# Two-layer graph network on 8 cores: the second half of a weight matrix on another queue, and three tiles of products ahead of it

## The chip, the cores and the metric

The kernel runs on the eight cores of one Trainium2 chip. Each core computes one graph of the batch on its own; the cores exchange nothing. The time is the device time of the slowest core in microseconds, and the median of several runs is compared.

## What is computed

For each of 8 graphs with 1024 nodes and 256 features:

```python
deg = sum(adj, -1); agg = (adj @ x) / max(deg, 1e-6)
x = layernorm(x + relu(concat([x, agg]) @ W.T))          # W: 256 x 512
Ah = adj + I; dh = rsqrt(sum(Ah, -1)); An = dh * Ah * dh.T
x = layernorm(x + relu(An @ x @ kernel + bias))
```

All data are float32. The first layer is computed as y = x W2, with the aggregation of y behind it, so the product of x with both halves of W's columns stands at the start of everything.

## The kernel before

The nodes are 8 tiles of 128. Each float32 matrix is split into a rounded part (hi) and the rest (lo), and each product is the sum of three matmuls: hi with hi, hi with lo, lo with hi. The features are the contracted dimension of the first product and come in two halves of 128 (index f = 0, 1), so W lies in the on-chip memory as `w_raw[:, f]`, 128 x 512 for each f (256 KB), and a tile of x is kept transposed as `xt_raw[:, t]`, 128 x 2 x 128 (128 KB, both halves f together). One tile needs 6 matmuls of 512 columns, three with the first half of W and three with the second; 8 tiles need 48. They go to eight PSUM banks, one per tile.

**Queues.** SP issues all loads in one row: W's first half, tiles 0 and 1 of xT, W's second half, tiles 2 and 3, then two pairs of tiles, then the eight 512 KB slices of adj with x between them, the second layer's weights and the bias (`load_w`, `load_xt`, `load_adj`). Each load has its own semaphore.

**Rounding.** ACT rounds one half of W's columns (`round_w2`) and the tiles of xT (`round_xt`, from tile 1 on), DVE rounds the other half of W's columns (`round_w1`) and tile 0, and DVE computes all the lo parts (`lower_xt`, `lower_w`). The order on each engine is the order in which the code is written. Later in the head ACT copies finished products out of PSUM (`read_y`), DVE takes their lo part (`lower_y`), and both split the slices of adj (`round_adj`, `lower_adj`).

**PE.** It runs 18 matmuls on a constant (`keep_busy`), then `first_products`: the three matmuls of tile 0 and of tile 1 with W's first half, and then, after a wait for the second half, the other three of both. The remaining tiles follow with six matmuls each; a loop over `XT_GROUPS` does tiles 2 to 7. Then come eight aggregations (24 matmuls each, `aggregate`), the gather and the projections of the second layer. The order of PE's work is fixed by hand. The three matmuls of a tile wait for `xt_hi_act`, `xt_lo_done`, `w1_hi_done`, `w2_hi_done` and `w_lo_done`.

Of the kernel before, what the change touches and what calls it, by code (L numbers as in the profile page):

```python
# [18 lines left out]
XT_GROUPS = ((0, 1), (1, 2), (2, 3), (3, 4), (4, 6), (6, 8))  # L19
# [9 lines left out]
def gnn_two_layers(nc, adjT, x, xT_first, xT_pairs, w, k, bias, out, out_last):  # L29
# [7 lines left out]
    with ctx:  # L37
        def sb(name, shape, dt=F32, align=32):
            return ctx.enter_context(nc.sbuf_tensor(name, shape, dt, align_bytes=align))

        def sem(name):
            return ctx.enter_context(nc.semaphore(name))
# [10 lines left out]
        xt_hi = sb("xt_hi", [P, T, FT, P], F32R, LINE)  # L53
        xt_lo = sb("xt_lo", [P, T, FT, P], F32R, LINE)

        w_raw = sb("w_raw", [P, FT, 2 * F])
        w_hi = sb("w_hi", [P, FT, 2 * F], F32R)
        w_lo = sb("w_lo", [P, FT, 2 * F], F32R)
# [41 lines left out]
        w_loaded = [sem(f"w_loaded{f}") for f in range(FT)]  # L100
# [8 lines left out]
        xt_hi_dve, xt_hi_act, xt_lo_done = sem("xt_hi_dve"), sem("xt_hi_act"), sem("xt_lo_done")  # L109
        y_done, y_lo_done, xw1_out = sem("y_done"), sem("y_lo_done"), sem("xw1_out")  # L110
# [26 lines left out]
        def cols(t):  # L137
            return slice(t * P, (t + 1) * P)
# [19 lines left out]
        @block.sync  # L158
        def _(sp):
            def load_xt(g):  # L160
                t0, t1 = XT_GROUPS[g]
                source = xT_first[g] if g < SINGLE else xT_pairs[g - SINGLE]
                sp.dma_start(xt_raw[:, t0:t1], source).then_inc(xt_loaded[g], 16)  # L163

            def load_adj(t):
                sp.dma_start(raw[:, t], adjT[t]).then_inc(adj_loaded[t], 16)

            def load_x(h):
                sp.dma_start(x_sb[:, h * TH:(h + 1) * TH], x[h]).then_inc(x_loaded[h], 16)

            def load_w(f):
                sp.dma_start(w_raw[:, f], w[f]).then_inc(w_loaded[f], 16)  # L172

            load_w(0)
            load_xt(0)
            load_xt(1)
            load_w(1)
            for g in range(2, len(XT_GROUPS)):
                load_xt(g)
            for t in range(TH):  # L180
                load_adj(t)
            load_x(0)
            for t in range(TH, T):
                load_adj(t)
            load_x(1)
            sp.dma_start(k_raw[:], k).then_inc(k_loaded, 16)
            sp.dma_start(bias_sb[:], bias).then_inc(bias_loaded, 16)
            for t in range(T):
                sp.wait_ge(diag_done, t + 1)
                sp.wait_ge(agg_done, t + 1)  # L190
                sp.dma_start(a_hi[:, t, cols(t)].bitcast(F32),
                             diag_hi[:, t].bitcast(F32)).then_inc(diag_placed[t], 16)
                sp.dma_start(a_lo[:, t, cols(t)].bitcast(F32),
                             diag_lo[:, t].bitcast(F32)).then_inc(diag_placed[t], 16)
            for q in range(T // 2 - 1):

                sp.wait_ge(out_ready, 2 * q + 2)
                sp.dma_start(out[q], x1[:, 2 * q:2 * q + 2]).then_inc(out_stored, 16)

            for scaled, t in ((last_scaled_dve, T - 1), (last_scaled_act, T - 2)):  # L200
                sp.wait_ge(scaled, 1)
                sp.dma_start(out_last[t - (T - 2)], x1[:, t]).then_inc(out_stored, 16)
            sp.wait_ge(out_stored, 16 * (T // 2 + 1))
# [20 lines left out]
        def _(act):  # L224
            def copy(o, i):
                return nc.scalar.activation(o, i, ACT.Copy)  # L226

            def round_xt(g):
                t0, t1 = XT_GROUPS[g]
                act.wait_ge(xt_loaded[g], 16)  # L230
                copy(xt_hi[:, t0:t1], xt_raw[:, t0:t1]).then_inc(xt_hi_act, 1)

            def read_y(t):

                act.wait_ge(y_done, t + 1)
                copy(y_hi[:, t, 0:F], banks[:, t, 0:F])
                copy(x1[:, t], banks[:, t, F:2 * F]).then_inc(xw1_out, 1)
# [49 lines left out]
            def norm1(q):  # L287
                act.wait_ge(nb1_done, q + 1)
                for t in (2 * q, 2 * q + 1):
                    nc.scalar.activation(x1[:, t], x1[:, t], ACT.Identity, scale=rstd1[:, t:t + 1],  # L290
                                         bias=nb1[:, t:t + 1]).then_inc(out_ready, 1)

            nc.scalar.preload_act_table(ACT.Abs_reciprocal_sqrt)
            def round_w2(f):
                act.wait_ge(w_loaded[f], 16)
                copy(w_hi[:, f, 0:F], w_raw[:, f, 0:F]).then_inc(w2_hi_done, 1)

            round_w2(0)
            round_xt(1)
            round_w2(1)  # L300
            for g in range(2, len(XT_GROUPS)):
                round_xt(g)
                if g >= SINGLE:
                    read_y(g - SINGLE)
# [40 lines left out]
        def _(dve):  # L345
            def minus(o, a, hi):
                return nc.vector.tensor_tensor(o, a, hi.bitcast(F32), ALU.subtract)  # L347

            def lower_xt(g):
                t0, t1 = XT_GROUPS[g]  # L350
                minus(xt_lo[:, t0:t1], xt_raw[:, t0:t1], xt_hi[:, t0:t1]).then_inc(xt_lo_done, 1)

            def round_w1(f):
                dve.wait_ge(w_loaded[f], 16)
                nc.vector.tensor_copy(w_hi[:, f, F:2 * F], w_raw[:, f, F:2 * F]).then_inc(w1_hi_done, 1)

            def lower_w(f):
                dve.wait_ge(w2_hi_done, f + 1)
                dve.wait_ge(w1_hi_done, f + 1)
                minus(w_lo[:, f], w_raw[:, f], w_hi[:, f]).then_inc(w_lo_done, 1)  # L360

            def lower_y(t):

                dve.wait_ge(xw1_out, t + 1)
                minus(y_lo[:, t], banks[:, t, 0:F], y_hi[:, t, 0:F]).then_inc(y_lo_done, 1)
# [160 lines left out]
            dve.wait_ge(xt_hi_dve, 1)  # L526
            lower_xt(0)
            lower_w(0)
            dve.wait_ge(xt_hi_act, 1)
            lower_xt(1)  # L530
            round_w1(1)
            lower_w(1)
            for g in range(2, len(XT_GROUPS)):
                dve.wait_ge(xt_hi_act, g)
                lower_xt(g)
                if g >= SINGLE:
                    lower_y(g - SINGLE)
# [73 lines left out]
        def _(pe):  # L611
            def mm(o, stationary, moving, start=False, stop=False):
                return nc.tensor.matmul(o, stationary, moving, start=start, stop=stop)  # L613
# [14 lines left out]
            def first_products():  # L628

                def part(t, f, left, right, last=False):  # L630
                    return mm(banks[:, t], left[:, t, f], right[:, f], start=f == 0 and left is xt_hi and right is w_hi,
                              stop=last)

                pe.wait_ge(w2_hi_done, 1)
                pe.wait_ge(w1_hi_done, 1)
                pe.wait_ge(xt_hi_dve, 1)
                part(0, 0, xt_hi, w_hi)
                pe.wait_ge(xt_lo_done, 1)
                part(0, 0, xt_lo, w_hi)
                pe.wait_ge(w_lo_done, 1)  # L640
                part(0, 0, xt_hi, w_lo)
                pe.wait_ge(xt_hi_act, 1)
                part(1, 0, xt_hi, w_hi)
                part(1, 0, xt_hi, w_lo)
                pe.wait_ge(xt_lo_done, 2)
                part(1, 0, xt_lo, w_hi)
                pe.wait_ge(w2_hi_done, 2)
                pe.wait_ge(w1_hi_done, 2)
                part(0, 1, xt_hi, w_hi)
                part(0, 1, xt_lo, w_hi)  # L650
                part(1, 1, xt_hi, w_hi)
                part(1, 1, xt_lo, w_hi)
                pe.wait_ge(w_lo_done, 2)
                part(0, 1, xt_hi, w_lo, True).then_inc(y_done, 1)
                part(1, 1, xt_hi, w_lo, True).then_inc(y_done, 1)

            def aggregate(t):
                pe.wait_ge(adj_hi_done, t + 1)
# [36 lines left out]
            pe.wait_ge(warm_ready, 1)  # L695
            keep_busy(WARM)
            first_products()
            for g, (t0, t1) in enumerate(XT_GROUPS):
                for t in range(max(t0, 2), t1):
                    pe.wait_ge(xt_lo_done, g + 1)  # L700
                    for f in range(FT):
                        mm(banks[:, t], xt_hi[:, t, f], w_hi[:, f], start=f == 0)
                        mm(banks[:, t], xt_hi[:, t, f], w_lo[:, f])
                        last = mm(banks[:, t], xt_lo[:, t, f], w_hi[:, f], stop=f == FT - 1)
                    last.then_inc(y_done, 1)
# [83 lines left out]
```

## Time and profile before

| | us |
|---|---|
| Median of 3 runs (77.1 to 77.44) | 77.34 |
| The profiled execution | 77.57 |
| Its span, on the slowest core (core 3) | 75.7 |
| Spans of the eight cores | 74.1 to 75.7 |
| PE busy in the span | 67.8 (90%) |
| DVE, ACT, POOL busy | 53.3, 34.6, 16.8 |

The span goes from the first to the last instruction of a core, and the time has 1.87 us around it. PE is the busy engine; its busy share is near full from 9 us to 70 us. The views used below are the spans of the cores, the chain of waits (the work that ended last, followed back from the end), the timeline (instructions in order of time, with the idle time of the engine ahead of each and what ended it in square brackets) and the windows (busy time and transfer rate in given stretches).

### The profile page before, as it was taken

How to read it: one execution, taken by the hardware profiler on the slowest of the kernel's cores; microseconds unless marked ns; L12 is line 12 of the kernel's file. 1: busy time of each engine (PE TensorE's matmuls, PEld its weight loads, DVE VectorE, ACT ScalarE, POOL GpSimd, SP SyncE). 2: the span in 40 equal slices, each digit the busy share in tenths (PEclk: the TensorE clock that was granted, in tenths of full speed). 3: DMA queues.
4: the chain of work that ended last, by engine and by line, in shares of the span. 5: the costliest groups of instructions: out<-in, count | busy, mean ns of one | idle time of the engine just before them, and what ended most of it. 6: DMA issues, size and time to landing. Idle time of an engine off the chain costs nothing.

```text
span 75.7 us, 1297 instructions; the slowest of 8 cores (74.1 to 75.7 us)
## 1 busy us (share of the span) xinstructions
PE 67.8 (90%) x452; PEld 62.9 (83%) x452; DVE 53.3 (70%) x164; ACT 34.6 (46%) x75; POOL 16.8 (22%) x31
## 2 busy tenths in 40 slices
PE   3999499999999999999999999999999999999000
PEld 3996388888999999999999888878999999999000
DVE  1081578399799999998992998901559973595950
ACT  6040577998975542702817215004101192717750
POOL 3000005769999998000000000000000000000000
PEclk9999999999999999999999999999999999999955
DMA  0957999999999832202202200000000003030303
GB/s 2 264 90 184 322 331 325 342 320 359 312 331 369 310 98 67 69 6 75 69 3 69 64 5 0 0 0 0 0 9 0 4 16 122 0 139 0 139 0 139
DMA packets 5909, 9.37 MB, mean 124 GB/s; under 512 B 656, under 2 KB 3600, under 8 KB 5904
## 3 DMA queue, kind: packets, MB, share of 16 engines
q1 hardware_dynamic: 5904, 9.31, 38.7%
q8 instruction: 3, 0.05, 0.3%
q14 instruction: 2, 0.02, 0.1%
HBM read 7.21 MB, written 1.05 MB: 109 GB/s over the span
## 4 chain that ended last, share of the span: by engine, by line
PE 81%; DMA 8%; DVE 3%; SPq 2%; ACT 1%; issue 1%; DVEq 0%; ACTq 0%
PE banks L613 81%; DMA w_raw<-w 8%; DVE x L453 1%; SPq L163 1%; ACT x L341 1%; DVE stats L463 1%; ACT w_hi L226 1%; SPq L172 0%; DVE rs_corr L510 0%; DVE moments L467 0%; DVE rs_value L473 0%; DVE rstd L514 0%; DVE shift L500 0%; DVE x L503 0%; DVEq L508 0%
## 5 line engine op out<-in xcount | busy, mean ns | idle before, releaser
L613 PE MATMUL banks<-y_hi,adj_hi 128*128 128x258 f32 x64 | 18.1, 283 | 0.0
L613 PE MATMUL banks<-y_hi,adj_lo 128*128 128x258 f32 x64 | 18.0, 281 | 0.0
L613 PE MATMUL banks<-y_lo,adj_hi 128*128 128x256 f32 x64 | 18.0, 281 | 0.0
L613 PE MATMUL banks<-adj_hi,x1s_hi 128*128 128x256 f32 (+1 forms) x48 | 15.3, 319 | 0.0
L613 PE MATMUL banks<-adj_hi,x1s_lo 128*128 128x256 f32 (+1 forms) x48 | 15.3, 319 | 0.0
L613 PE MATMUL banks<-adj_lo,x1s_hi 128*128 128x256 f32 (+1 forms) x48 | 15.3, 319 | 0.0
L613 PEld LDWEIGHTS banks<-y_lo,adj_hi 128*128 128x128 f32 x64 | 12.1, 189 | 0.0
L613 PEld LDWEIGHTS banks<-y_hi,adj_hi 128*128 128x128 f32 x64 | 12.1, 189 | 0.0
L613 PEld LDWEIGHTS banks<-y_hi,adj_lo 128*128 128x128 f32 x64 | 12.1, 189 | 0.0
L347 DVE TENSOR_TENSOR adj_lo<-adj_raw,adj_hi 128x1024 fp32r<-128x1024 f32 x8 | 10.6, 1341 | 1.0 <-ACT adj_hi L226 1.0
L613 PEld LDWEIGHTS banks<-adj_lo,x1s_hi 128*128 128x128 f32 x48 | 9.0, 188 | 0.7
L613 PEld LDWEIGHTS banks<-adj_hi,x1s_hi 128*128 128x128 f32 x48 | 9.0, 188 | 0.7
L613 PEld LDWEIGHTS banks<-adj_hi,x1s_lo 128*128 128x128 f32 x48 | 9.0, 188 | 0.7
L226 ACT ACTIVATE adj_hi<-adj_raw 128x1024 fp32r<-128x1024 f32 x8 | 8.4, 1070 | 1.5 <-DMA adj_raw<-adjT 1.5
L216 POOL TENSOR_TENSOR adj_diag<-adj_raw,ident 128x128 f32<-128x128 f32 x8 | 6.2, 773 | 11.5 <-DMA adj_raw<-adjT 11.5
L613 PE MATMUL banks<-w_hi,xt_hi 128*128 128x512 f32 x16 | 6.8, 426 | 1.1 <-ACT w_hi L226 1.1
L613 PE MATMUL banks<-w_hi,xt_lo 128*128 128x512 f32 x16 | 6.5, 405 | 0.0
L613 PE MATMUL banks<-w_lo,xt_hi 128*128 128x512 f32 x16 | 6.5, 414 | 0.0
L253 ACT ACTIVATE x<-x,neg_mean_rstd,rs_inverse 128x256 f32<-128x256 f32 x7 | 3.9, 596 | 5.6 <-DVE neg_mean_rstd L412 5.6
L220 POOL TENSOR_TENSOR adj_diag_lo<-adj_diag,adj_diag_hi 128x128 fp32r<-128x128 f32 x8 | 5.9, 734 | 0.6
L347 DVE TENSOR_TENSOR gath_lo<-banks,gath_hi 128x256 fp32r<-128x256 f32 (+1 forms) x6 | 3.0, 510 | 4.1 <-ACT gath_hi L226 3.9
L226 ACT ACTIVATE gath_hi<-banks 128x256 fp32r<-128x256 f32 (+1 forms) x6 | 2.6, 449 | 6.8 <-PE banks L613 6.7
(75 smaller groups left out, 114.3 us busy)
## 6 DMA issues: line engine op xcount, KB each, us to landing
adj_raw<-adjT SPq DMA_DIRECT2D x8, 512.0 KB, 11.5
x_sb<-x SPq DMA_DIRECT2D x2, 512.0 KB, 14.1
out<-x SPq DMA_DIRECT2D x3, 256.0 KB, 2.0
w_raw<-w SPq DMA_DIRECT2D x2, 256.0 KB, 4.7
xt_raw<-xT_first SPq DMA_DIRECT2D x4, 128.0 KB, 4.6
xt_raw<-xT_pairs SPq DMA_DIRECT2D x2, 256.0 KB, 6.4
adj_hi<-adj_diag_hi SPq DMA_DIRECT2D x8, 64.0 KB, 1.8
adj_lo<-adj_diag_lo SPq DMA_DIRECT2D x8, 64.0 KB, 1.9
```

The source lines that it names most:

```text
L163: sp.dma_start(xt_raw[:, t0:t1], source).then_inc(xt_loaded[g], 16)
L216: nc.gpsimd.tensor_tensor(diag[:, t], raw[:, t, t], ident[:], ALU.add).then_inc(diag_sum, 1)
L220: nc.gpsimd.tensor_tensor(diag_lo[:, t], diag[:, t], diag_hi[:, t].bitcast(F32), ALU.subtract).then_inc(diag_done, 1)
L226: return nc.scalar.activation(o, i, ACT.Copy)
L253: nc.scalar.activation(x1[:, t], x1[:, t], ACT.Identity, scale=inv[:, t, 1:2], bias=nb[:, t:t + 1]).then_inc(x1_done, 1)
L341: nc.scalar.activation(x1[:, T - 2], x1[:, T - 2], ACT.Copy, scale=rstd1[:, T - 2:T - 1]).then_inc(last_scaled_act, 1)
L347: return nc.vector.tensor_tensor(o, a, hi.bitcast(F32), ALU.subtract)
L453: nc.vector.scalar_tensor_tensor(x1[:, t], proj1_bank(t), inv[:, t, 0:1], x1[:, t], ALU.mult, ALU.max).then_inc(resid1_done, 1)
L463: nc.vector.bn_stats(stats1[:, t], x1[:, t]).then_inc(stats1_done, 1)
L613: return nc.tensor.matmul(o, stationary, moving, start=start, stop=stop)
```

## The change

W's second half is no longer issued by SP, but by ACT, as ACT's first instruction, ahead of its load of the activation table. On SP the third tile of xT moves up into the place behind tile 1. ACT rounds tile 2 of xT ahead of the second half of W, DVE takes tile 2's lo part ahead of its work on the second half, and PE does the three matmuls with W's first half for tiles 0, 1 and 2, and then the three with its second half for these tiles. The loop behind begins at tile 3.

```diff
             load_w(0)
             load_xt(0)
             load_xt(1)
-            load_w(1)
-            for g in range(2, len(XT_GROUPS)):
+            load_xt(2)
+            for g in range(3, len(XT_GROUPS)):
                 load_xt(g)
...
+            act.dma_start(w_raw[:, 1], w[1]).then_inc(w_loaded[1], 16)
             nc.scalar.preload_act_table(ACT.Abs_reciprocal_sqrt)
...
             round_xt(1)
+            round_xt(2)
             round_w2(1)
-            for g in range(2, len(XT_GROUPS)):
+            for g in range(3, len(XT_GROUPS)):
...
-            dve.wait_ge(xt_hi_act, 1)
-            lower_xt(1)
+            for g in (1, 2):
+                dve.wait_ge(xt_hi_act, g)
+                lower_xt(g)
             round_w1(1)
             lower_w(1)
...
-                pe.wait_ge(xt_hi_act, 1)
-                part(1, 0, xt_hi, w_hi)
-                part(1, 0, xt_hi, w_lo)
-                pe.wait_ge(xt_lo_done, 2)
-                part(1, 0, xt_lo, w_hi)
+                for t in (1, 2):
+                    pe.wait_ge(xt_hi_act, t)
+                    part(t, 0, xt_hi, w_hi)
+                    part(t, 0, xt_hi, w_lo)
+                    pe.wait_ge(xt_lo_done, t + 1)
+                    part(t, 0, xt_lo, w_hi)
                 pe.wait_ge(w2_hi_done, 2)
                 pe.wait_ge(w1_hi_done, 2)
-                part(0, 1, xt_hi, w_hi)
-                part(0, 1, xt_lo, w_hi)
-                part(1, 1, xt_hi, w_hi)
-                part(1, 1, xt_lo, w_hi)
+                for t in range(3):
+                    part(t, 1, xt_hi, w_hi)
+                    part(t, 1, xt_lo, w_hi)
                 pe.wait_ge(w_lo_done, 2)
-                part(0, 1, xt_hi, w_lo, True).then_inc(y_done, 1)
-                part(1, 1, xt_hi, w_lo, True).then_inc(y_done, 1)
+                for t in range(3):
+                    part(t, 1, xt_hi, w_lo, True).then_inc(y_done, 1)
```

PE, from the first product of tile 1 to the first product of the tile behind the group; the names in brackets are the semaphores that a matmul waits for. Before:

```order
L613 MATMUL banks<-w_hi,xt_hi 128x512 [waits xt_hi_act]
L613 MATMUL banks<-w_lo,xt_hi 128x512
L613 MATMUL banks<-w_hi,xt_lo 128x512 [waits xt_lo_done]
L613 MATMUL banks<-w_hi,xt_hi 128x512 [waits w1_hi_done,w2_hi_done]
L613 MATMUL banks<-w_hi,xt_lo 128x512
L613 MATMUL banks<-w_hi,xt_hi 128x512
L613 MATMUL banks<-w_hi,xt_lo 128x512
L613 MATMUL banks<-w_lo,xt_hi 128x512 [waits w_lo_done]
L613 MATMUL banks<-w_lo,xt_hi 128x512
L613 MATMUL banks<-w_hi,xt_hi 128x512 [waits xt_lo_done]
```

The same place now:

```order
L616 MATMUL banks<-w_hi,xt_lo 128x512 [waits xt_lo_done]
L616 MATMUL banks<-w_hi,xt_hi 128x512 [waits xt_hi_act]
L616 MATMUL banks<-w_lo,xt_hi 128x512
L616 MATMUL banks<-w_hi,xt_lo 128x512 [waits xt_lo_done]
L616 MATMUL banks<-w_hi,xt_hi 128x512 [waits w1_hi_done,w2_hi_done]
L616 MATMUL banks<-w_hi,xt_lo 128x512
L616 MATMUL banks<-w_hi,xt_hi 128x512
L616 MATMUL banks<-w_hi,xt_lo 128x512
L616 MATMUL banks<-w_hi,xt_hi 128x512
L616 MATMUL banks<-w_hi,xt_lo 128x512
L616 MATMUL banks<-w_lo,xt_hi 128x512 [waits w_lo_done]
L616 MATMUL banks<-w_lo,xt_hi 128x512 x2
```

Three matmuls of tile 2 now stand ahead of the wait for the second half of W, and behind it nine instead of six.

DVE, from tile 0's rounding to the work behind W's second half. Before:

```order
L347 TENSOR_TENSOR xt_lo<-xt_raw,xt_hi 128x256
L347 TENSOR_TENSOR w_lo<-w_raw,w_hi 128x512
L347 TENSOR_TENSOR xt_lo<-xt_raw,xt_hi 128x256
L355 CAST w_hi<-w_raw 128x256
L347 TENSOR_TENSOR w_lo<-w_raw,w_hi 128x512
L347 TENSOR_TENSOR xt_lo<-xt_raw,xt_hi 128x256 x2
```

The same place now:

```order
L349 TENSOR_TENSOR xt_lo<-xt_raw,xt_hi 128x256
L349 TENSOR_TENSOR w_lo<-w_raw,w_hi 128x512
L349 TENSOR_TENSOR xt_lo<-xt_raw,xt_hi 128x256 x2
L357 CAST w_hi<-w_raw 128x256
L349 TENSOR_TENSOR w_lo<-w_raw,w_hi 128x512
L349 TENSOR_TENSOR xt_lo<-xt_raw,xt_hi 128x256
```

Tile 2's lo part stands ahead of the cast of W's second half, which waits behind it.

## Rows read from the trace of the kernel before

**Rows 1.** Spans of the cores: span, mean granted TensorE clock.

```profile
core 2: 74.1 us, clock 0.996
core 3: 75.7 us, clock 0.976
core 5: 75.2 us, clock 0.988
```

**Rows 2.** Chain of waits, core 3: start us, duration us, what.

```profile
2.10 6.18 DMA w_raw<-w
...
8.31 0.42 ACT w_hi L226
...
8.78 61.20 PE banks L613 x427
```

**Rows 3.** Timeline of PE, core 3: start us, duration us, engine, line, operation.

```profile
1.19 4.21 PE L613 MATMUL banks<-warm 128*128 128x256 f32 x18 [1.19 <-DVE warm L521]
5.20 0.63 PE L613 MATMUL banks<-w_hi,xt_hi 128*128 128x512 f32 x1
...
6.48 0.63 PE L613 MATMUL banks<-w_hi,xt_hi 128*128 128x512 f32 x1
...
7.28 0.40 PE L613 MATMUL banks<-w_hi,xt_lo 128*128 128x512 f32 x1
8.78 0.50 PE L613 MATMUL banks<-w_hi,xt_hi 128*128 128x512 f32 x1 [1.10 <-ACT w_hi L226]
...
9.35 0.40 PE L613 MATMUL banks<-w_hi,xt_hi 128*128 128x512 f32 x1
...
18.43 0.28 PE L613 MATMUL banks<-y_hi,adj_hi 128*128 128x258 f32 x1
18.55 0.28 PE L613 MATMUL banks<-y_lo,adj_hi 128*128 128x256 f32 x1
```

**Rows 4.** Timeline of ACT and DVE, core 3, the head.

```profile
0.74 1.28 ACT L293 ACT_TABLE_LOAD   x1 [0.74 <-PEq L777]
...
4.05 0.42 ACT L226 ACTIVATE w_hi<-w_raw 128x256 fp32r<-128x256 f32 x1 [2.03 <-DMA w_raw<-w]
...
4.58 0.43 DVE L347 TENSOR_TENSOR xt_lo<-xt_raw,xt_hi 128x256 fp32r<-128x256 f32 x1
...
8.31 0.30 DVE L355 CAST w_hi<-w_raw 128x256 fp32r<-128x256 f32 x1 [2.37 <-DMA w_raw<-w]
...
8.64 0.74 ACT L226 ACTIVATE xt_hi<-xt_raw 128x256 fp32r<-128x256 f32 x2
```

**Rows 5.** Timeline of SP's DMA issues, core 3: start us, duration us, what.

```profile
0.74 0.37 SPq L172 DMA_DIRECT2D w_raw<-w  x1
...
2.10 0.43 SPq L172 DMA_DIRECT2D w_raw<-w  x1
```

**Rows 6.** Windows, core 3: length, engines' busy us, granted clock, DMA share, GB/s.

```profile
4.00:4.50 0.50, 0.50 (x4) 0.50 (x4) 0.45 (x2) 0.42 (x1) 0.00 (x0) 1.00 0.11 33
4.50:5.50 1.00, 1.00 (x6) 1.00 (x5) 0.97 (x3) 0.42 (x1) 0.00 (x0) 1.00 0.71 107
...
7.50:9.50 2.00, 0.90 (x4) 0.64 (x4) 1.04 (x3) 1.07 (x3) 0.00 (x0) 1.00 1.06 324
0.00:4.00 4.00, 2.81 (x13) 2.81 (x14) 0.28 (x2) 1.28 (x1) 0.75 (x7) 1.00 0.47 129
0.00:7.00 7.00, 5.81 (x23) 5.39 (x24) 2.14 (x7) 2.12 (x3) 0.75 (x7) 1.00 0.56 129
```

**Rows 7.** Chain of waits, core 5.

```profile
2.57 5.76 DMA xt_raw<-xT_first
```

**Rows 8.** Timeline of PE, core 5.

```profile
17.60 0.28 PE L613 MATMUL banks<-y_hi,adj_hi 128*128 128x258 f32 x1
```

**Rows 9.** Timeline of ACT, core 1.

```profile
8.54 0.74 ACT L226 ACTIVATE xt_hi<-xt_raw 128x256 fp32r<-128x256 f32 x2 [0.29 <-DMA xt_raw<-xT_first]
```

**Rows 10.** Timeline of DVE, core 3, around the first aggregation.

```profile
14.84 1.31 DVE L347 TENSOR_TENSOR adj_lo<-adj_raw,adj_hi 128x1024 fp32r<-128x1024 f32 x1 [0.52 <-ACT adj_hi L226]
...
19.00 0.75 DVE L347 TENSOR_TENSOR y_lo<-banks,y_hi 128x256 fp32r<-128x256 f32 x2
```

**Rows 11.** Windows, core 5.

```profile
0.00:6.30 6.30, 4.82 (x21) 4.35 (x21) 1.90 (x6) 2.12 (x3) 0.74 (x7) 1.00 0.61 147
```

More of the change, by code:

```diff
@@ L528, in _ @@
             lower_w(0)
-            dve.wait_ge(xt_hi_act, 1)
-            lower_xt(1)
+            for g in (1, 2):
+                dve.wait_ge(xt_hi_act, g)
+                lower_xt(g)
             round_w1(1)
             lower_w(1)
-            for g in range(2, len(XT_GROUPS)):
+            for g in range(3, len(XT_GROUPS)):
                 dve.wait_ge(xt_hi_act, g)
@@ L698, in _ @@
             for g, (t0, t1) in enumerate(XT_GROUPS):
-                for t in range(max(t0, 2), t1):
+                for t in range(max(t0, 3), t1):
                     pe.wait_ge(xt_lo_done, g + 1)
```

## The prediction, made before the changed kernel ran

> **What bounds the kernel now.** Read the spans of the cores first [rows 1]: core 3 is the slowest with 75.7 us, the fastest, core 2, has 74.1. Then the chain of waits of core 3 [rows 2]: W's second half (below: W1; the first half is W0) is issued at 2.10 us, takes 6.18 us to land at 8.28, is rounded by ACT in 0.42 us, and from 8.78 to 69.97 us PE works without a gap. So everything between W1's landing and the last projection is matmul time, and a change of the head can move the end only through the moment from which PE is never late again. The PE rows [rows 3] show that moment: the last warm-up matmul gives way to the first product at 5.20, six products with W0 run until about 7.5, PE waits 1.10 us for W1, and the remaining 42 products run from 8.78 until the first aggregation matmul at 18.43. That is 10.14 us after W1 landed.
>
> Two paces are in these rows. From 5.20 to 6.48 a product of 512 columns starts every 0.427 us, which is 1.2 GHz; from 9.35 to 18.43 forty products take 9.08 us, 0.227 us each, near 2.4 GHz. PE had been busy with warm-up matmuls since 1.19 when the pace rose at about 7.0 [rows 3], and the column of the granted clock reads 1.00 in either stretch [rows 6].
>
> The other cores say that W1 is not the only late transfer. On core 5 the chain starts with the third tile of xT (xt2), which lands at 8.33, after W1; its aggregation starts at 17.60 [rows 7, 8]. On core 1 too ACT sits idle until 8.54 for a tile of xT [rows 9].
>
> **The change, part by part.** *Order on PE.* No matmul is added or removed: 48 products stay. Nine instead of six need W0 alone, so 39 instead of 42 come after W1. Three products at 0.227 us are 0.68 us that move ahead of W1, into a wait of 1.10 us on core 3.
>
> *The new waits.* PE now waits for xt2 ahead of the second half, where it waited for W1 only. Behind xt2's landing at L stand ACT's rounding (0.42), DVE's xt_lo (0.43) and then, because the second cast of W stands behind that xt_lo on DVE, the cast of 0.30 [rows 4]; with the hand-overs seen there W1's halves are ready at L + 1.2. PE then has 39 products, 39 x 0.227 + 0.11 for the first one after a wait = 8.96 us. So where xt2 is last, the aggregation starts at L + 10.15. Before, it was 10.14 after W1's landing. **The change therefore gains, on core 3, what xt2 will land earlier than W1 landed before**, until PE is never blocked. That floor is 5.20 + (7.51 - 5.20) for six products + 42 x 0.227 = 17.04, a gain of 1.39 us.
>
> *ACT's issue.* One DMA issue stands ahead of ACT's table load; the same issue costs SP 0.37 to 0.43 us [rows 5]. ACT's load took 0.74 to 2.02 and its first work came at 4.05 [rows 4], so 2 us of idle time hide it; without that cover it would be 0.4 us.
>
> *SP's queue.* The third tile of xT and everything behind it is issued one slot (0.43 us and a hand-over) earlier; W1 itself 2.10 - 0.74 = 1.36 us earlier [rows 5].
>
> *What the transfers make of it.* This is the unknown term. W0 and W1 are 262 KB each, xt0 to xt3 131 KB each. On core 3 by 4.00 us 129 GB/s x 4.00 = 516 KB had moved: W0, xt0 and xt1. Then the DMA engines stood nearly idle, 0.11 busy and 33 GB/s from 4.00 to 4.50, 107 GB/s in the next microsecond, although W1 had been issued at 2.10 [rows 5]; 324 GB/s came only after 7.5 [rows 6]. In the new order xt2 needs W0, W1 and three tiles: 917 KB, a mark that the old curve passes just after 7.0 us (129 x 7.0 = 903 KB), with a landing a microsecond or more later (on core 3 no later than 8.64, where ACT takes up xt2 without waiting; 8.54 on core 1, 8.33 on core 5 [rows 4, 7, 9]).
> Bound above: the same curve, L = 8.3 to 8.6. Bound below: no dip, 324 GB/s from 4.00 on; the missing 401 KB take 1.24 us, 5.25, plus 1.1 to 1.5 us to the landing: L = 6.3 to 6.8. I take 7.3, between them: with W1 in flight from the start the engines have work in the idle stretch, but nothing shows that they would run at full rate there.
> On these rows the engines stand idle with work issued. The Trainium skill, in DMA: Bandwidth & Descriptors, section Issuing engines are not separate DMA queues, says that a second issuing engine saves only the time to initiate, since all run on the same 16 engines; by that, the upper bound would hold.
>
> *W0 and the start.* W0 no longer has the engines to itself. On core 3 W0 and xt0 were rounded before 4.58, when DVE began xt_lo, and PE took them only at 5.20, when the warm-up ended [rows 3, 4]: 0.62 us of slack. Sharing with W1's 262 KB costs up to 262 / 324 = 0.81 us at the rate of a full stretch [rows 6], so the start moves by 0 to 0.2; if the dip is not filled, xt0 (655 KB) comes at about 6.3 and the start moves by a microsecond, but then xt2 is later still and decides. I take 5.2 to 5.6; 0.4 us at the slow pace costs 0.2 us, since the later products are fast.
>
> *Behind the head.* DVE's adj_lo for the first aggregation was done at 16.15 [rows 10], ahead of even the floor of 17.04, and the last y_lo at 19.75 [rows 10], where the aggregation reaches that tile 21 matmuls after its start, at 0.12 us each [rows 3], 18.43 + 2.52 = 20.95. These 1.2 us shrink by what the adj tiles, which do not land earlier with PE, hold up ACT and DVE; I keep half of it.
>
> **The sum.** With L = 7.3 the aggregation starts at 17.45; from there to the span's end it is 75.7 - 18.43 = 57.27 us on core 3 and 75.2 - 17.60 = 57.6 on core 5. The slowest core ends at 74.7 to 75.05; I take 74.9, 0.8 us less than 75.7. The profiled execution took 77.57 us, 1.87 more than its span, and the median of the runs is 0.23 below it: 74.9 + 1.87 - 0.23 = **76.5 us**.
>
> **Rivals.** *A, PE is never blocked.* For it speaks the idle stretch. Then the start and the pace decide: 17.04 + 57.27 = 74.3 on core 3, 74.6 on a core with core 5's tail and core 3's slow start, so 75.9 to 76.2 us.
> *B, the same byte curve.* Then xt2 lands as before, 8.33 on core 5, and the aggregation starts at 8.33 + 10.15 = 18.48 where it was 17.60 [rows 7, 8]. Core 5 becomes the slowest: 75.2 + 0.88 = 76.1, or 77.7 us; core 3 with L = 8.3 stays at 75.7, so 77.3 to 77.7. It has for it that core 5 had moved 147 x 6.30 = 926 KB by 6.30 [rows 11], the mark for xt2, and xt2 was not there until 8.33 all the same.
> *C, slower: the first transfers stand in each other's way.* W1 shares the engines with W0 from 2 us on, so xt0, xt1 and xt2 wait behind both halves. By the Trainium skill (same page, section Queues, rings and completion order) an engine alternates between the queues it has work for. If the slow stretch belongs to W1 and now begins with it, the mark is passed at 6.6 to 7.1, hardly before that of core 3, and if the lag from the mark to the landing is everywhere the 2.0 us of core 5 (8.33 - 6.30), xt2 comes at 8.6 to 9.1: aggregation 18.75 to 19.25, span 76.0 to 76.9 by the two tails, so 77.7 to 78.5 us. It decides where xt2 lands after 8.5 us on any core.
> *D, W1 does not come earlier from ACT's queue.* If it landed as before, at 8.28, the reordering alone would save three products, 0.68 us on core 3, and nothing on core 5: 75.2 span, 76.9 us.
>
> **Numbers.** Forecast 0.40, A 0.25, B 0.20, C 0.12, D 0.03. A difference of 0.5%, 0.39 us, is about what a measurement of this kernel can tell from none: faster is below 76.95, slower above 77.73. Faster: A and nearly all of the forecast, 0.63; slower: C and a third of B, 0.18; the same: the rest, 0.19. The range goes from a tenth below A's lower end, 75.8, to B's upper end, 77.8; C and a little of A lie outside, 0.15.
>
> **What would show it.** Right: W1 lands before 7 us, PE's wait ahead of the second half is under 0.5 us and is for xt2 (or its xt_lo), the DMA rate between 4 and 5.5 us is above 200 GB/s, the aggregation starts at 17.0 to 17.7 on all cores, and the rest of the span stays 57.2 to 57.6 us. Wrong: a first product well after 5.6 us; a wait of a microsecond for xt2; the same dip in the rate; or PE waits inside the first aggregation.

## The result: 2.7% slower, and the profile after

| | before | after |
|---|---|---|
| Median of 5 runs, us | 77.34 (77.1 to 77.9) | 79.45 (79.14 to 80.05) |
| Ratio, 95% interval | | 1.0272 (1.0224 to 1.032) |
| The profiled execution, us | 77.57 | 80.05 |
| Its slowest core and span, us | core 3, 75.7 | core 5, 78.2 |

The prediction was 76.5 us, faster, with a range of 75.8 to 77.8. The kernel became slower, and the time is outside the range. (As a rule the ratios here leave out executions more than 1.5% above the fastest of their kernel and those in which half of the chip was slower; where that bears on a reading, it is said there.)

The spans of the cores after [rows 1]. Before they were 74.1 to 75.7; now some cores gain and others lose, core 5 most with 3 us:

```profile
core 3: 74.5 us, clock 0.978
core 4: 75.1 us, clock 0.983
core 5: 78.2 us, clock 0.971
core 7: 77.4 us, clock 0.975
```

The chain of waits of core 5 after [rows 2, 7], start, duration, what:

```profile
0.74 0.38 SPq L172
...
1.17 6.20 DMA xt_raw<-xT_first
7.39 0.30 DVE xt_hi L527
...
8.06 0.70 DVE w_lo L349
8.80 63.64 PE banks L616 x431
```

The chain no longer leads over W1 or xt2. It leads over **xt0**, the first tile, which is issued at 1.17 us and is there only at 7.37. From 8.80 PE is again never late, so everything is decided ahead of the third product.

The timeline of PE on core 5 after [rows 3, 8]:

```profile
1.19 4.21 PE L616 MATMUL banks<-warm 128*128 128x256 f32 x18 [1.19 <-DVE warm L523]
7.83 0.47 PE L616 MATMUL banks<-w_hi,xt_hi 128*128 128x512 f32 x1 [2.43 <-DVE xt_hi L527]
...
8.80 0.80 PE L616 MATMUL banks<-w_lo,xt_hi 128*128 128x512 f32 x1
9.40 0.63 PE L616 MATMUL banks<-w_hi,xt_hi 128*128 128x512 f32 x1
9.82 0.63 PE L616 MATMUL banks<-w_lo,xt_hi 128*128 128x512 f32 x1
...
12.27 0.39 PE L616 MATMUL banks<-w_hi,xt_lo 128*128 128x512 f32 x1
12.49 0.39 PE L616 MATMUL banks<-w_hi,xt_hi 128*128 128x512 f32 x1
...
20.91 0.28 PE L616 MATMUL banks<-y_hi,adj_hi 128*128 128x258 f32 x1
```

Two things cost time here. PE stands idle for 2.43 us between the warm-up and the first product. And then the slow pace is back: products start every 0.427 us from 9.40 on, and only from 12.27 every 0.227. The ten products from 7.83 to 12.27 take 4.44 us. Two of them also wait for the lo parts; on a core that kept the fast pace with a late start (core 7 of b1, below) the first ten take 2.93 us with the same waits, so the pace costs about 1.5 us. The first aggregation starts at 20.91, before at 17.60 [rows 8]; from there to the span's end it is 57.3 us, where it was 57.6.

ACT, DVE and the issues on core 5 after [rows 4, 5]:

```profile
0.73 0.40 ACTq L293 DMA_DIRECT2D w_raw<-w  x1
0.74 0.38 SPq L172 DMA_DIRECT2D w_raw<-w  x1
...
6.99 0.42 ACT L226 ACTIVATE w_hi<-w_raw 128x256 fp32r<-128x256 f32 x1 [4.54 <-DMA w_raw<-w]
...
7.39 0.29 DVE L527 CAST xt_hi<-xt_raw 128x256 fp32r<-128x256 f32 x1
```

W0 and W1 are issued in the same moment. W0, rounded at 3.62 on this core before, is rounded at 6.99. All cores, from the same two views (us):

| core | 0 | 1 | 2 | 3 | 4 | 5 | 6 | 7 |
|---|---|---|---|---|---|---|---|---|
| W0 rounded, before | 3.46 | 3.93 | 3.41 | 4.05 | 3.51 | 3.62 | 3.69 | 4.05 |
| after | 4.44 | 4.90 | 5.94 | 4.32 | 4.57 | 6.99 | 4.47 | 5.32 |
| first product, before | 5.20 | 5.20 | 5.20 | 5.20 | 4.75 | 5.15 | 5.20 | 5.20 |
| after | 6.21 | 6.97 | 6.75 | 5.20 | 5.36 | 7.83 | 5.31 | 6.97 |
| first aggregation, before | 17.47 | 17.95 | 16.90 | 18.43 | 17.46 | 17.60 | 17.51 | 17.85 |
| after | 18.95 | 19.80 | 19.45 | 17.28 | 17.66 | 20.91 | 18.26 | 20.11 |

Cores 3, 4 and 6, whose first product starts by 5.36, have no slow products behind the wait for tile 1. Core 3 gains 1.15 us. The five with a first product after 6 us lose both the start and the pace.

Where did W0's time go? The DMA queues of core 5 after, from 3.0 to 3.5 us and then from 1.5 to 4.0 us (q1 is SP's queue, q10 ACT's; packets, MB, share of the 16 engines' time):

```profile
q10 hardware_dynamic: 39, 0.08, 44.2%
q1 hardware_dynamic: 37, 0.08, 42.8%
...
q10 hardware_dynamic: 111, 0.22, 34.3%
q1 hardware_dynamic: 133, 0.25, 29.5%
```

And before, 1.5 to 4.0 us:

```profile
q1 hardware_dynamic: 420, 0.53, 83.6%
```

By 4 us 0.53 MB of SP's queue had come before: W0, xt0 and xt1. Now it is 0.25 MB, about W0 alone, and the other 0.22 MB are W1's. From 3.0 to 3.5 us the engines serve the two queues in equal shares (39 and 37 packets), and the sum by 4 us (0.47 MB) is no larger than before. That they alternate is what the Trainium skill says in DMA: Bandwidth & Descriptors, section Queues, rings and completion order; the packet counts agree here, and those of a4 below do not.

Two more readings belong to this. On cores 1, 2, 5 and 7 0.47 to 0.52 MB had come by 4 us, and W0 is rounded at 4.90 to 6.99; on cores 0, 3, 4 and 6 it was 0.61 to 0.65 MB, and W0 is rounded at 4.32 to 4.57. So the second queue took W0's bytes on half of the cores and added bytes on the others. And on core 5 the first packets of all came at about 2.4 us, where it was 1.7 before.

The windows of core 5 after [rows 6, 11]: length, busy us of the engines, granted clock, DMA share, GB/s:

```profile
4.00:4.50 0.50, 0.50 (x4) 0.50 (x4) 0.00 (x0) 0.00 (x0) 0.00 (x0) 1.00 0.59 201
4.50:5.50 1.00, 0.90 (x5) 0.60 (x3) 0.00 (x0) 0.00 (x0) 0.00 (x0) 1.00 0.78 213
```

On core 5 the dip was filled as forecast: over 200 GB/s, where this core had 98 from 4.0 to 5.5 us before, and core 3 had shown 33 and 107 [rows 6]. Only core 1 does the same (221 GB/s from 4.0 to 5.5 us); the other six have 131 to 186. Nor had every core a dip like core 3's: before, the eight had 73 to 173 GB/s in this stretch. On core 5 the bytes came too late for the two transfers that PE needs first.

### The profile page after: what moved, and what is told of

Same layout as the page of the kernel before. It is cut to its first block, busy times and chain, and to the rows that moved or that the text cites. A ratio compares the mean times of both kernels' runs of the same rounds, so it can differ in the third digit from the quotient of the medians.

```text
span 78.2 us, 1297 instructions; the slowest of 8 cores (74.5 to 78.2 us)
## 1 busy us (share of the span) xinstructions
PE 68.8 (88%) x452; PEld 63.4 (81%) x452; DVE 52.9 (68%) x164; ACT 34.1 (44%) x75; POOL 16.1 (21%) x31
## 4 chain that ended last, share of the span: by engine, by line
PE 81%; DMA 8%; DVE 4%; issue 1%; ACT 1%; SPq 0%; DVEq 0%; ACTq 0%
PE banks L616 81%; DMA xt_raw<-xT_first 8%; DVE x L455 1%; DVE w_lo L349 1%; ACT x L343 1%; DVE stats L465 1%; SPq L172 0%; DVE rs_corr L512 0%; DVE xt_hi L527 0%; DVE moments L469 0%; DVE rs_value L475 0%; DVE rstd L516 0%; DVE shift L502 0%; DVE xt_lo L349 0%; DVE x L505 0%
## 5 line engine op out<-in xcount | busy, mean ns | idle before, releaser
L616 PEld LDWEIGHTS banks<-w_hi,xt_hi 128*128 128x128 f32 x16 | 3.4, 214 | 3.4 <-ACT w_hi L226 2.7
L616 PE MATMUL banks<-warm 128*128 128x256 f32 x20 | 4.6, 410 | 1.2 <-DVE warm L523 1.2
```

## The experiments

Theory S: the second queue takes turns from W0 and xt0, so PE starts late. Theory O: the order of three tiles itself costs. Theory Q: a second queue costs whenever it is used. Theory P, for the second batch: half of the loss is not PE's idle time (theory I) but the slow pace after it. Diffs are against the changed kernel where nothing else is said.

### a1: W1 back on SP's queue, three tiles ahead kept

```diff
             load_xt(2)
+            load_w(1)
...
-            act.dma_start(w_raw[:, 1], w[1]).then_inc(w_loaded[1], 16)
```

> The order of the three tiles is kept on ACT, DVE and PE, but W's second half goes back to SP, behind the third tile of xT, so nothing is in flight beside W's first half. Theory S (the second half, in flight beside the first, delays the first half and tile 0, PE starts late and its pace stays low): first product at 5.2 us on all cores again, the second half lands at 8.0 to 8.6, aggregation starts at 17.3 to 18.1, 76.7 to 77.4 us. Theory O (the order of the three tiles with its wait for the third one costs the time): as slow as the changed kernel, 78.5 to 80. Theory Q (a second queue costs, whenever it is used): as S.

77.2 us, ratio 0.9983 (0.9946 to 1.0021). W0 is rounded at 3.4 to 3.9, the first product starts at 4.7 to 5.2, the first aggregation at 16.8 to 17.8. The order of three tiles costs nothing, and alone it gains nothing that can be measured. O falls.

### a2: the kernel before, with only W1 moved to ACT's queue

```diff
-            load_w(1)
...
+            act.dma_start(w_raw[:, 1], w[1]).then_inc(w_loaded[1], 16)
             nc.scalar.preload_act_table(ACT.Abs_reciprocal_sqrt)
```

> The order of before on ACT, DVE and PE (two tiles), only W's second half is issued by ACT as its first instruction. Theory S: first products between 5.2 and 7.8 us as in the changed kernel, with the low pace behind them, 78.7 to 80 us. Theory O: no slower than before, 76.5 to 77.4. Theory Q: as S.

79.27 us (median of the three executions in the ratio), ratio 1.0276 (1.0188 to 1.0364): the whole loss. W0 is rounded at 4.2 to 6.2 and the first product starts at 5.2 to 7.0, although W1 is rounded as early as 5.5 to 7.2, where it was 6.8 to 8.3. So W1 did come earlier by the move, and the kernel lost by it.

Not every late core lost the pace as well. Timeline of PE, core 1:

```profile
6.53 0.47 PE L613 MATMUL banks<-w_hi,xt_hi 128*128 128x512 f32 x1 [1.13 <-DVE xt_hi L525]
...
8.07 0.39 PE L613 MATMUL banks<-w_lo,xt_hi 128*128 128x512 f32 x1
```

After 1.13 us of idle time the fast pace is kept, and the first aggregation follows 11.53 us after the first product, at 18.06. On core 2, after 1.64 us, it takes 13.13 us.

### a3: ACT's issue behind the table load

```diff
-            act.dma_start(w_raw[:, 1], w[1]).then_inc(w_loaded[1], 16)
             nc.scalar.preload_act_table(ACT.Abs_reciprocal_sqrt)
+            act.dma_start(w_raw[:, 1], w[1]).then_inc(w_loaded[1], 16)
```

> The changed kernel with ACT's issue of W's second half behind its table load, at about 2.0 us in place of 0.74. Theory S: the first half has most of its bytes by the time the second half's packets start, so it lands within 0.3 us of before, the first product starts at 5.2 to 5.6 us, 76.5 to 77.5 us. Theory O: 79 to 80, as the changed kernel. Theory Q: 78.5 to 80.

79.0 us, ratio 1.0219 (1.0167 to 1.0272). S had expected the loss to go, but the edit did not do what it was meant to. Timeline of ACT, core 1:

```profile
0.74 1.28 ACT L293 ACT_TABLE_LOAD   x1 [0.74 <-PEq L780]
0.77 0.38 ACTq L294 DMA_DIRECT2D w_raw<-w  x1
```

The issue leaves at 0.77 us, while the table is still being loaded; it is as early as in the changed kernel. The run repeats that kernel, then, and tells nothing of a later issue. It does show that the order of these two costs the table load 0.43 us at most (it starts at 1.17 in the changed kernel), which lies in idle time.

### a4: ACT's issue behind its rounding of W0

```diff
-            act.dma_start(w_raw[:, 1], w[1]).then_inc(w_loaded[1], 16)
...
             round_w2(0)
+            act.dma_start(w_raw[:, 1], w[1]).then_inc(w_loaded[1], 16)
```

> The changed kernel with ACT's issue of W's second half behind its rounding of the first half, so only when the first half has landed (about 4.4 us). Theory S: first product at 5.2 us, the second half lands at 7 to 8.5, 76.6 to 77.8 us. Theory O: 79 to 80. Theory Q: 78 to 80, since the second queue then shares with tiles of xT.

84.08 us (six executions, 82.58 to 84.68), ratio 1.0892 (1.0805 to 1.098), which no theory had. W0 is rounded at 3.4 to 3.9 and the first product starts at 4.75 to 5.2, as before the change, so the half of S that concerns W0 holds. But W1 now comes far too late. Chain of waits, core 3:

```profile
3.85 7.37 DMA w_raw<-w
...
11.71 63.30 PE banks L616 x424
```

The DMA queues of core 3, from 6.0 to 7.5 us and from 7.5 to 9.0:

```profile
q1 hardware_dynamic: 184, 0.28, 95.1%
...
q1 hardware_dynamic: 136, 0.27, 66.4%
q10 hardware_dynamic: 89, 0.17, 35.7%
```

Issued at 3.85, W1 moves nothing before 7.5, and only then shares the engines with SP's queue. If the engines always took turns between the two queues, W1's first packets would have come sooner; the runs do not show why they did not. PE waits 3.08 us for it, and its products run at the slow pace behind that wait: from 11.71 to the first aggregation it is 11.75 us on core 3 for 39 products, where the prediction's 8.96 us hold at the fast pace.

### b1: 30 warm-up matmuls

```diff
-WARM = 18
+WARM = 30
```

> The changed kernel with 30 in place of 18 warm-up matmuls, so that PE has no idle time ahead of the first product where that comes late. Theory P (half of the loss is the pace: PE sits idle up to 2.4 us ahead of the first product, and its matmuls of 512 columns then start every 0.43 us for up to nine more, or fall back to that pace): the pace is 0.23 us from about 7 us on, on all cores, and the time falls by 0.6 to 1.5 us against the changed kernel's 79.45, to 78.0 to 78.9. Theory I (only the idle time counts): same or slower than the changed kernel, 79.3 to 80, since the added matmuls can only push products back.

78.28 us, ratio 1.0067 (1.0025 to 1.0109). W0 and xt0 are as late as in the changed kernel (W0 rounded at 4.1 to 6.4), and the first product starts at 6.15 to 7.37. But PE has no long idle time ahead of it. Timeline of PE, core 7:

```profile
1.19 5.86 PE L616 MATMUL banks<-warm 128*128 128x256 f32 x30 [1.19 <-DVE warm L523]
7.22 0.47 PE L616 MATMUL banks<-w_hi,xt_hi 128*128 128x512 f32 x1 [0.17 <-DVE xt_hi L527]
...
8.52 0.40 PE L616 MATMUL banks<-w_hi,xt_hi 128*128 128x512 f32 x1
8.76 0.40 PE L616 MATMUL banks<-w_lo,xt_hi 128*128 128x512 f32 x1
...
18.77 0.28 PE L616 MATMUL banks<-y_hi,adj_hi 128*128 128x258 f32 x1
```

The pace is the fast one from the fourth product on, and the first aggregation follows 11.55 us after the first product, where it was 13.08 on core 5 of the changed kernel. Of its 2.7 points, then, **about 2.0 are the pace** and 0.7 the late start, which the added matmuls make in part themselves: on core 1 tile 0 is rounded by 5.84, and the first product starts at 7.37, when the warm-up ends. The two ratios are from different batches, each against its own executions of the kernel before. The spans say the same: the slowest core of an execution has 75.9 to 76.3 us in all eleven, and 77.2 to 78.2 in the five of the changed kernel. (Four of the eleven have 3.0 to 3.4 us outside that span, the others about 2; this is not explained.) P holds.

The kernel before is not free of late cores either. Of the 13 executions of it beside b1 to b4, six have one or two cores of 76.8 to 78.0 us and are left out of the ratio; b1 has no such core. None of the six was profiled, so that they lose the pace too is not shown.

### b2: the kernel before, with 8 warm-up matmuls

```diff
-WARM = 18
+WARM = 8
```

> The kernel before with 8 in place of 18 warm-up matmuls, nothing else: PE is idle from about 3.0 us to its first product at 4.3 to 4.7, with every transfer as before. Theory P: the products run at one per 0.43 us until later than 7 us on most cores, aggregation starts later than the 16.9 to 18.4 of before on the slowest cores, 77.6 to 79 us. Theory I: the first products come earlier and nothing else changes, 76.8 to 77.5 us.

79.87 us, ratio 1.0281 (1.0223 to 1.0339), with the transfers untouched: W0 is rounded at 3.3 to 4.5. The first product even starts earlier, at 4.3 to 5.1. Timeline of PE, core 0:

```profile
1.19 2.08 PE L613 MATMUL banks<-warm 128*128 128x256 f32 x8 [1.19 <-DVE warm L521]
4.84 0.77 PE L613 MATMUL banks<-w_hi,xt_hi 128*128 128x512 f32 x1 [1.57 <-DVE xt_hi L525]
...
12.38 0.63 PE L613 MATMUL banks<-w_hi,xt_lo 128*128 128x512 f32 x1
12.81 0.63 PE L613 MATMUL banks<-w_hi,xt_hi 128*128 128x512 f32 x1
```

1.57 us of idle time ahead of the first product, and at 12.81 the pace is still 0.427. The pace alone can cost as much as the whole change. Here too it does not on every core: core 6, after 1.07 us of idle time, starts its aggregation at 17.22.

### b3: the kernel before, with the second layer's weights on ACT's queue

```diff
-            sp.dma_start(k_raw[:], k).then_inc(k_loaded, 16)
...
+            act.dma_start(k_raw[:], k).then_inc(k_loaded, 16)
             nc.scalar.preload_act_table(ACT.Abs_reciprocal_sqrt)
```

> The kernel before, with SP's order unchanged but for the second layer's weights (256 KB, not needed before 27 us), which ACT now issues as its first instruction. Theory S (whatever is in flight on a second queue takes turns with W's first half): W's first half lands at 4.3 to 7 us in place of 3.4 to 4.1, and W's second half, still on SP, later too; 79.5 to 81 us. Rival (it is W's second half itself, the same memory or the same tile in two queues): first half at 3.4 to 4.1, 77 to 77.6 us.

80.17 us, ratio 1.0313 (1.0219 to 1.0407). W0 is rounded at 4.1 to 5.8, the first product starts at 5.2 to 6.9. These 256 KB are needed only 50 us later, and they cost as much as W1. What matters is that they come beside W0 and xt0, not what they are.

### b4: W1 on SP's queue, directly behind W0

```diff
             load_w(0)
+            load_w(1)
             load_xt(0)
...
-            act.dma_start(w_raw[:, 1], w[1]).then_inc(w_loaded[1], 16)
```

> The changed kernel with W's second half on SP, right behind its first half and ahead of the tiles of xT: the same bytes ahead of tile 0 as in the changed kernel, but one queue. Theory S as put for turns between queues: W's first half lands at 3.4 to 4.1 us as before, tile 0 at 4.6 to 5.5, first product at 5.2 to 5.9, 77.0 to 78.2 us. Rival B (the bytes ahead of tile 0 are what matters, on whichever queue): W's first half as before, but tile 0 at 4.7 to 7.4 and 79 to 80 us as the changed kernel.

79.1 us, ratio 1.0187 (1.0108 to 1.0265). With one queue W0 is on time again, at 3.46 to 4.23, but xt0 stands behind both halves. Timeline of core 5:

```profile
3.58 0.42 ACT L227 ACTIVATE w_hi<-w_raw 128x256 fp32r<-128x256 f32 x1 [1.56 <-DMA w_raw<-w]
...
6.32 0.29 DVE L527 CAST xt_hi<-xt_raw 128x256 fp32r<-128x256 f32 x1 [2.44 <-DMA xt_raw<-xT_first]
...
6.76 0.76 PE L616 MATMUL banks<-w_hi,xt_hi 128*128 128x512 f32 x1 [1.36 <-DVE xt_hi L527]
```

The second queue is therefore no condition of the loss. 256 KB ahead of xt0 are enough for most of it; the second queue delays W0 in addition.

### b5 and e1: only xt2, 128 KB, on ACT's queue

```diff
-            load_xt(2)
+            load_w(1)
...
-            act.dma_start(w_raw[:, 1], w[1]).then_inc(w_loaded[1], 16)
+            act.dma_start(xt_raw[:, 2:3], xT_first[2]).then_inc(xt_loaded[2], 16)
```

> The order of three tiles, but ACT issues the third tile of xT (128 KB) as its first instruction, and W's second half (256 KB) stays on SP in its old place: half the bytes on the second queue. Theory S (turns with the first queue, by the bytes): W's first half at 3.6 to 5 us, tile 0 at 4.3 to 5.5, between the kernel before and the changed one, and the time with it, 77.5 to 78.9 us. Rival (any second queue costs the whole amount): first half at 4.3 to 7 us, 79.3 to 80.5 us.

One execution counts, the profiled one, 77.02 us: W0 rounded at 3.6 to 4.4, first product at 4.8 to 5.5, first aggregation at 16.9 to 17.9. So the same kernel ran once more:

> The same kernel as b5_xt2_by_act (three tiles ahead, W1 on SP behind them as in a1_sp_order, only the 128 KB of xt2 issued by ACT first), to have its time over several rounds. Theory S+P (bytes that go beside W0 and xt0 delay the first product, and the pace is lost once the first product is late by over half a microsecond): with half the bytes of W1 the first product stays at 4.8 to 5.6 us, so the pace holds, and the kernel is within 0.5% of the kernel before, 76.9 to 77.6 us. Rival Q (a transfer on a second queue costs, whatever its size): 2 to 3% slower, 78.9 to 79.8 us.

Six runs of 76.77 to 77.02 us give a ratio of 0.9934 (0.9907 to 0.9961). Q falls: half the bytes on the second queue do not cost 2%. But three more runs, of 78.05, 78.43 and 79.42 us, are left out of that ratio, and at least the profiled one, 78.05, lost its time as the changed kernel does, on one core. Timeline of core 7 in that run:

```profile
3.73 0.42 ACT L226 ACTIVATE w_hi<-w_raw 128x256 fp32r<-128x256 f32 x1 [1.29 <-DMA w_raw<-w]
...
5.63 0.29 DVE L527 CAST xt_hi<-xt_raw 128x256 fp32r<-128x256 f32 x1 [1.60 <-DMA xt_raw<-xT_first]
...
6.07 0.77 PE L616 MATMUL banks<-w_hi,xt_hi 128*128 128x512 f32 x1 [0.67 <-DVE xt_hi L527]
```

Its span is 76.2 us, while the other seven cores have 74.2 to 74.8. Of 17 runs of the kernel before that stand beside it two have one late core as well (spans of 77.3 and 77.8 in runs of 79.16 and 79.71 us). With these runs put back the means are 77.48 (9 runs) and 77.66 (17 runs), which is no clear gain.

### d1 and d2: W1 behind four tiles, and behind six, on SP's queue

Against a1; PE does the three matmuls with W0 for four (six) tiles ahead of those with W1, and the other engines follow; ACT and DVE take up the first tiles of y only behind the last tile of xT.

```diff
-            load_xt(1)
-            load_xt(2)
+            for g in range(1, 4):
+                load_xt(g)
             load_w(1)
```

(In d2 it is `range(1, 5)`, four single tiles and the first pair.)

> One queue; W's second half on SP behind four tiles of xT, and PE does these four with W's first half, then with its second. By theory S with the pace nothing delays the start: first product at 4.7 to 5.2 us, the second half lands at 8.4 to 9, 36 products after it, aggregation starts at 17.2 to 17.9, 76.5 to 77.3 us, at or a little below the kernel before. Against it: a second half that lands later than 9.3 us, or ACT's and DVE's later work on y and adj, which holds up the first aggregation; then 77.5 to 78.5.

77.32 us, ratio 0.997 (0.9945 to 0.9994), the first aggregation at 16.3 to 17.8.

> As with four tiles, but six (the first pair of tiles too) ahead of W's second half: 18 products before it and 30 after. By theory S with the pace: the second half lands at 9.3 to 10, PE has work until about 9.5, aggregation starts at 16.9 to 17.6 on all cores, 76.0 to 77.0 us. Against it: y comes late and in a burst, so ACT's and DVE's work on y and the first slices of adj ends after PE asks for it, waits inside the first aggregation, 77 to 78.5 us.

78.28 us, ratio 1.0126 (1.0082 to 1.0171), though the first aggregation starts at 17.0 to 18.0, no later than before. Seven of eight cores now wait inside it, 0.2 to 0.4 us. Chain of waits, core 5:

```profile
18.90 1.44 DVE adj_lo L349
20.33 0.34 DVE y_lo L349
...
20.72 49.52 PE banks L616 x367
```

All y tiles are finished late and together, and DVE takes the lo part of one behind a slice of adj. These waits are less than half of the 1 us lost; the rest is not shown. So four tiles do better than six, and the order of the head is worth about 0.3%.

## Why the prediction was wrong

**The step that failed is "W0 and the start".** It took 5.2 to 5.6 us for the first product; it is 5.2 to 7.83, over 6 us on five of eight cores. Two terms of that step were mis-sized.
- *The delay.* Sharing with W1 was priced at up to 262 / 324 = 0.81 us, from the rate of a full stretch. But at the start the engines moved 129 GB/s on average [rows 6], and on the cores that lost most W1's bytes came out of the same 0.5 MB by 4 us. W0 was up to 3.4 us later. Turns explain a part of this: with equal shares W0 has to wait until about 0.52 MB have moved, soon after 4 us on core 5; the time from there to 6.99 is open. That 256 KB ahead of or beside xt0 are the cause, whichever they are, a2, b3 and b4 show.
- *The pace.* The text said that 0.4 us at the slow pace costs 0.2 us, since later products are fast. The slow pace was taken for a leftover of the start, gone at 7 us. On five cores it lasted for many products behind the late first one: on core 5 the first ten products take 4.44 - 2.93 = 1.51 us more than at the fast pace. b1 gives back 2.0 of 2.7 points with 12 more warm-up matmuls, and b2 loses 2.8% with 10 fewer.

**The clause that should have stopped it** was in the same step: if the start moves by a microsecond, "xt2 is later still and decides". It did not. A late start makes PE late for all of its 48 products, and by then everything behind, W1 and xt2, is there.

**What held.** xt2 was there by about 8.1 us at the latest, 0.8 behind the 7.3 taken; on cores 2 and 3 ACT takes it up by 7.1. On core 6 ACT rounds it at 8.08, and 8.08 + 10.15 = 18.23 against a first aggregation at 18.26. Core 3, with its start at 5.20, came to 17.28, between the floor of 17.04 and the forecast of 17.45. The dip was filled on two cores; ACT's issue was hidden; nothing changed behind the head (57.2 to 57.4 us to the end). Of the three cores whose first product started by 5.36, cores 3 and 4 begin the aggregation in the forecast 17.0 to 17.7, at 17.28 and 17.66; core 6, where xt2 came at about 8.1, does not. The time is that of the slowest core.

**The rivals.** C named the mechanism, the first transfers in each other's way, and the sign. It placed the price at xt2, 77.7 to 78.5 us, "decides where xt2 lands after 8.5 us"; xt2 landed before that on every core, and xt0 decided. Without the pace it missed the size, too (79.45). A, B and D did not decide the time.

**On the page of the Trainium skill that was weighed**, DMA: Bandwidth & Descriptors, section Issuing engines are not separate DMA queues: that a second issuing engine saves only the time to initiate would, by the prediction, have kept xt2 at 8.3 to 8.6 us; it came by 8.1. By the packet counts above the second queue also changes what is served first, from W0 alone to W0 and W1 in turns, and there the loss begins.

**What stays open.** On core 5 SP's queue had moved 0.25 MB by 4.0 us, nearly all of W0, yet W0 counted as landed only at 6.99. Which of the 16 engines held its last packets was not looked into, nor why the first packets came late there, nor why it is other cores in other runs. Nor is it shown why like idle times cost the pace on one core and not on another: 1.13 us cost nothing on core 1 of a2, and after 0.67 us on core 7 of e1 the aggregation comes 12.88 us behind the first product. An issue of W1 by ACT at about 2 us, which a3 was to try, was not tried.

## What to carry to other kernels

In these runs the order within one queue worked as a priority and protected the transfer that is needed first (a1); 256 KB moved to a second queue (a2, b3), or ahead in the same one (b4), delayed it. So follow the first consumer, not only the one whose transfer is moved. And price idle time of PE by what it does to the pace of the matmuls behind it, and try, as b1 did, to keep PE busy up to the first real product.

## What the runs showed of the hardware

- **The pace falls back even after it had risen.** Timeline of PE, core 7 of the changed kernel, after 1.60 us of idle time:

```profile
8.27 0.40 PE L616 MATMUL banks<-w_hi,xt_hi 128*128 128x512 f32 x1
8.51 0.53 PE L616 MATMUL banks<-w_lo,xt_hi 128*128 128x512 f32 x1
8.83 0.63 PE L616 MATMUL banks<-w_hi,xt_lo 128*128 128x512 f32 x1
9.26 0.63 PE L616 MATMUL banks<-w_hi,xt_hi 128*128 128x512 f32 x1
```

  0.24 us from 8.27 to 8.51, then 0.43 until 11.82, with no wait between. The granted clock shows this fall, on core 7:

```profile
8.80:12.00 3.20, 3.20 (x9) 2.50 (x8) 1.63 (x3) 0.56 (x1) 0.08 (x1) 0.50 0.91 294
```

  Core 5 reads 0.51 from 9.40 to 12.20. These two had their first products at the fast pace. On cores 0, 1 and 2 the products were slow from the first one on, and there the column reads 1.00 all the same, as in the slow stretch of the kernel before [rows 3, 6]: ahead of the first rise only the distance of the starts shows the pace.
- **A late transfer on a second queue can stand still**: at least 3.65 us from the issue to its first packets on core 3 of a4; from 6.0 to 7.5 us SP's queue took 95% of the engines' time.
- **A DMA issue does not wait for a table load ahead of it on ACT** (0.77 against 0.74 to 2.02 us in a3).
